# Splitting the contraction of out_proj into two row tiles of TensorE, in a Mamba-style vision tower

## The chip, the core and the metric

The kernel runs on one core of a Trainium2 chip as one program. The metric is the device time of that core in microseconds (us): three runs of the kernel before gave 650.6, 650.9 and 646.48 us, the median is 650.6 us.

## What is computed

The reference is a one-layer tower over 128 images. Only the middle third matters here:

```python
tokens = patches @ W.T + b ; h = concat(cls, tokens) * pos_embed      # K = 2352, 64 patches an image
xy_p = layernorm(h) @ in_proj_w.T                                     # 128 channels: v (64) and hs (64)
v, hs = silu(dwconv3(v)), silu(dwconv3(hs))
x_dbl = hs @ hs_proj_w.T ; dt, B, C = split(x_dbl)                    # 8, 8 and 8 columns
delta = softplus(dt @ dt_proj_w.T + 2 * dt_proj_b)
y = selective_scan(hs, delta, -exp(A_log), B, C) + hs * D             # 8 states
z = concat([v, y], -1)                                                # 64 + 64 channels
h = h + z @ out_proj_w.T                                              # out_proj and the residual add
h = h + moe(layernorm(h))                                             # top-1 of 6 experts, 128 -> 512 -> 128
```

All arrays are float32. The change touches the line with `z @ out_proj_w.T` and the residual add.

## The kernel before

The 128 images are cut into 16 chunks of 8 (`G = 16`). Everything before the experts is a software pipeline of 19 periods (`for c in range(PERIODS)`, L439 for TensorE, L888 for VectorE, L605 for ScalarE, L297 for the DMA queue of SyncE). Period c multiplies the patches of chunk c, does the front of chunk c-1 (norm, in_proj, convolution, the projections to dt, B and C), the scan of chunk c-2 and the outputs of chunk c-3 (the sum over states, out_proj, residual, transpose to rows). After the periods comes the expert phase, 75 tiles of 128 tokens.

**TensorE** has a hand-written order (L439 to L458). The 19 contraction tiles of the patch product (`tok_ktile`, L333, and the 48-row remainder L341) are its backbone, 512 columns each; between them stand, at fixed places, `front` at t = 2 (L372, L377), `variance` at t = 5 (L385), `out_proj` at t = 7 (L409), `project` at t = 13 (L397, L398) and `rows` at t = 14 (L417). Every float32 matmul of the program appears in the trace as two matmul instructions with a weight load each, so the 4 matmuls of out_proj are 8 instructions.

**The two halves.** The 8 images of a chunk are 512 columns of 128 channels in `h`. After in_proj they are folded: partitions 0 to 63 hold 64 channels of images 0 to 3, partitions 64 to 127 the same channels of images 4 to 7. `vu[:, k % 3, 0, :]` is v and `vu[:, k % 3, 1, :]` is y in that layout. So out_proj needs for half 0 only partitions 0 to 63 and for half 1 only 64 to 127. The four weights `wo[:, 2 * half + i, :]` are 128 rows high, with zeros in the rows of the other half (L1030, L1031); the kernel before contracts all 128 rows. Both halves go to the PSUM bank `psO` (256 columns each). The banks `psO` and `psR` (`ps6` and `ps7`) are used by `rows` as well, which puts the transposed tokens into them (L416), and `copy_rows` of ScalarE empties them (L582). out_proj(k) waits for both of these copies of the chunk before (`s_hrow`, 2k).

**Column tiles.** L377 and L385 already write 64 output partitions each and alternate between the lower and the upper 64 (`psI[CH * half:CH * half + CH, ...]`), with all 128 rows contracted.

**VectorE** does in a period: `evacuate` (L699), `outputs` (L713, L717, L721), `normalise` (L728), `conv` (L739, L743), `residual` (L751), `inputs` (L708), `scan` (L756), `softplus`, `stats`. In period 11 it also does the routing of the first 32 token tiles (L812 to L886), and the patches of period 12 wait for that.

**The SP queue** issues all loads in program order (L297 to L306). The patches of a chunk are six slots of 768 KB (`load_slot`, L274) and a remainder of 96 KB (L269), each reloaded as soon as TensorE has used it. After slot 2 the queue stores B and C of the chunk (`store_bc`, L280: it waits for ScalarE's copy L560 of `project`), after slot 3 it reads them back spread over 64 partitions (`spread_bc`, L289, two transfers of 1040 KB), and then come slots 4 and 5. Slot 4 is first used at t = 12, just before `project`. ScalarE's queue fills a scratch tensor with 512 KB in each of the periods 1 to 10 (L515).

Of the kernel before, what the change touches and what calls it, by code (L numbers as in the profile page):

```python
# [16 lines left out]
L = NP * NP + 1  # L17
LP = L - 1
# [4 lines left out]
CH = D // 2  # L23
# [11 lines left out]
HW = HB * LP  # L35
# [31 lines left out]
def tower(nc, x_main, x_rem, w_main, w_rem, early, late, w1, w2, consts, out):  # L67
    ctx = ExitStack()
    with ctx:
        def sb(name, shape, dt=F32):  # L70
            return ctx.enter_context(nc.sbuf_tensor(name, shape, dt))

        def sem(name):
            return ctx.enter_context(nc.semaphore(name))
# [13 lines left out]
        wo = par2[:, Q_WO:Q_WO + 4 * D].rearrange("p (a b) -> p a b", a=4)  # L88
# [21 lines left out]
        hb = sb("hb", [128, 4, CW])  # L110
# [4 lines left out]
        vu = sb("vu", [128, 3, 2, FW])  # L115
# [12 lines left out]
        h2T = sb("h2T", [128, CW])  # L128
# [19 lines left out]
        psX, psI, psZ, psB, psO, psR = ps[2:8]  # L148
# [20 lines left out]
        def by_image(flat, width):  # L169
            return flat.rearrange("p (b l) -> p b l", l=width)  # L170
# [51 lines left out]
        s_h2 = sem("s_h2")  # L222
# [101 lines left out]
        def _(pe):  # L324
# [75 lines left out]
            def out_proj(k):  # L400
                pe.wait_ge(s_zy, k + 1)
                if k >= 1:
                    pe.wait_ge(s_hrow, 2 * k)
                if k == ROUTE_AT - 2:
                    pe.wait_ge(s_rank_out, 1)
                for half in range(2):
                    for i in range(2):
                        src = by_image(vu[:, k % 3, i, :], L)[:, :, 1:L]
                        m = pe.matmul(by_image(psO[:, HW * half:HW * half + HW], LP), wo[:, 2 * half + i, :], src,  # L409
                                      start=(i == 0), stop=(i == 1))  # L410
                m.then_inc(s_op, 1)

# [26 lines left out]
            for c in range(PERIODS):  # L439
                for t in range(KT):  # L440
                    if c == 0 and t == 9:
                        setup_1()
                    if c == 0 and t == 14:
                        setup_2()
                    if t == 2 and live(c - 1):
                        front(c - 1)
                    if t == 5 and live(c - 1):
                        variance(c - 1)
                    if t == 7 and live(c - 3):
                        out_proj(c - 3)  # L450
                    if t == 13 and live(c - 1):
                        project(c - 1)
                    if t == 14 and live(c - 3):
                        rows(c - 3)
                    if t == 17 and c == ROUTE_AT:
                        ranks(0, c - 2)
                    if c < G:
                        tok_ktile(c, t)  # L458
# [192 lines left out]
        def _(dve):  # L651
# [39 lines left out]
            for kind in range(2):  # L691
                i = nc.vector.tensor_tensor(vh[:, kind, :, 1], psI[:, kind * HB:kind * HB + HB], r_cls[:, :], ALU.mult)
# [54 lines left out]
            def residual(k):  # L747
                dve.wait_ge(s_op, k + 1)
                if k >= 1:
                    dve.wait_ge(s_tr, 2 * k)  # L750
                nc.vector.tensor_tensor(h2T[:, :], psO[:, :], hb[:, k % 4, :], ALU.add).then_inc(s_h2, 1)  # L751

            def scan(k):
                dr()
# [133 lines left out]
            for c in range(PERIODS):  # L888
                if live(c - 1):
                    evacuate(c - 1)  # L890
                if live(c - 3):
                    outputs(c - 3)
                if live(c - 1):
                    normalise(c - 1)
                    conv(c - 1)
                if c == ROUTE_AT:
                    route_mask(0)
                if live(c - 3):
                    residual(c - 3)
                if live(c - 2):  # L900
                    inputs(c - 2)
                    scan(c - 2)
                if live(c - 1):
                    if c == 1:
                        dve.wait_ge(s_b2, 1)
                    softplus(c - 1)
                if live(c - 3):
                    stats(c - 3)
                if c == ROUTE_AT:
                    route_gate(0)  # L910
                    route_slots(0)
# [135 lines left out]
```

## Time and profile before

| | |
|---|---|
| median of three runs | 650.6 us (646.48 to 650.9) |
| the profiled execution, its own time | 647.33 us |
| its span, first to last instruction | 645.5 us |
| mean granted TensorE clock, share of 2.4 GHz | 0.938 |
| busy: TensorE, VectorE, ScalarE, GpSimd | 85%, 65%, 39%, 24% |
| periods 0 to 18 | up to about 449 us of the span |
| expert phase | about 451 us to the end |

Busy shares are means over stages with different limits. Read for each stage which engine never pauses and which wait ends last. A period is read off as the distance between two starts of L397 on TensorE; L397 stands at the same place (t = 13) in every period.

### The profile page before, as it was taken

To read this page: it belongs to the slowest core of one execution; us is meant where nothing else is said; L and a number is where in the kernel's file an instruction comes from. 1 tells how busy PE (TensorE), PEld (TensorE's weight loads), DVE (VectorE), ACT (ScalarE), POOL (GpSimd) and SP (SyncE) were. 2 spreads that over 40 slices of the span, in tenths; PEclk is the share of its full clock that TensorE was granted. 3 is DMA by queue.
4 is the path that set the end of the run, shared out by engine and by line. 5 is a ranking of instruction groups with operands and counts; after the bars stand their busy time and mean duration, and the time that the engine had idled before them with its cause. 6 is when DMAs were issued, how large, how long until landed. Compare 5 with 4: busy or idle time off the path is not lost.

```text
span 645.5 us, 8609 instructions
## 1 busy us (share of the span) xinstructions
PE 549.4 (85%) x2466; PEld 333.4 (52%) x2466; DVE 422.6 (65%) x819; ACT 253.7 (39%) x526; POOL 152.9 (24%) x144
## 2 busy tenths in 40 slices
PE   6899989999999999994999997334689575999992
PEld 2343344454444444451544443223689565999992
DVE  1124767977887887789779789975664332555550
ACT  0144434445444443442444444501534222455550
POOL 0000000000000000002888100000137777645452
PEclk9999989999999999996999999656879979999997
DMA  9959999999999999998699997830012222322210
GB/s 342 394 197 277 340 309 266 350 326 269 347 322 282 336 337 274 294 346 233 205 274 323 337 258 170 283 82 0 18 40 74 66 71 76 93 64 75 65 58 12
DMA packets 36733, 136.97 MB, mean 212 GB/s; under 512 B 6631, under 2 KB 17691, under 8 KB 34385
## 3 DMA queue, kind: packets, MB, share of 16 engines
q1 hardware_dynamic: 29552, 120.53, 60.8%
q0 software_dynamic: 4480, 8.87, 4.3%
q10 hardware_dynamic: 2656, 7.03, 3.0%
q8 instruction: 22, 0.36, 0.2%
q14 instruction: 23, 0.18, 0.1%
HBM read 121.72 MB, written 15.34 MB: 212 GB/s over the span
## 4 chain that ended last, share of the span: by engine, by line
PE 49%; DMA 22%; DVE 9%; POOL 7%; issue 5%; DVEq 3%; SPq 1%; ACT 1%; ACTq 1%; POOLq 0%
PE ps L333 23%; DMA ring<-x_main 14%; PE ps L475 7%; PE ps L485 6%; DMA bc_scratch<-bcs 5%; POOL expert_scratch L956 5%; PE ps L409 3%; POOL tokens_out L971 3%; DVEq L653 3%; DMA par<-late 2%; PE ps L377 2%; PE ps L398 1%; PE ps L341 1%; PE ps L372 1%; PE ps L417 1%
## 5 line engine op out<-in xcount | busy, mean ns | idle before, releaser
L333 PE MATMUL ps<-ring,wt 128*128 128x512 f32 x576 | 272.1, 609 | 12.0 <-DMA wt<-w_main 6.0
L333 PEld LDWEIGHTS ps<-ring,wt 128*128 128x128 f32 x576 | 105.3, 192 | 135.9 <-issue 115.3
L956 POOL DMA_INDIRECT expert_scratch<-hrow,slot x65 | 79.1, 1217 | 320.5 <-DVE slot L886 301.0
L971 POOL DMA_INDIRECT tokens_out<-ring x75 | 73.6, 981 | 162.7 <-DVE ring L931 148.8
L475 PE MATMUL ps<-xe,w1e 128*128 128x128 f32 x600 | 83.4, 284 | 0.0
L485 PE MATMUL ps<-ring,hid 128*128 x600 | 83.0, 283 | 0.0
L475 PEld LDWEIGHTS ps<-xe,w1e 128*128 128x128 f32 x600 | 77.0, 201 | 0.0
L485 PEld LDWEIGHTS ps<-ring,hid 128*128 128x128 f32 x600 | 75.7, 198 | 0.7 <-issue 0.2
L756 DVE TENSOR_TENSOR_SCAN dB<-dA,dB 128x2080 f32<-128x2080 f32 x16 | 71.9, 4492 | 1.5
L575 ACT ACTIVATE dA<-delta,acol 128x256 f32<-128x256 f32 x128 | 52.8, 494 | 30.2 <-DVE delta L768 30.2
L641 ACT ACTIVATE hid<-ps 128x512 f32<-128x512 f32 x75 | 44.8, 598 | 41.8 <-PE ps L475 41.7
L926 DVE COPY w1e<-ring 128x512 f32 x75 | 35.4, 471 | 34.1 <-PE ps L475 27.1
L409 PE MATMUL ps<-vu,par 128*128 128x256 f32 x128 | 34.1, 414 | 27.4 <-DVE vu L721 27.4
L635 ACT ACTIVATE xe<-ps,par 128x128 f32<-128x128 f32 x75 | 27.6, 368 | 62.7 <-PE ps L467 62.6
L919 DVE TENSOR_SCALAR xnr<-ring 128x128 f32<-128x128 f32 x75 | 26.5, 353 | 33.2 <-DMA ring<-expert_scratch 32.6
L467 PE MATMUL ps<-cst,xnr 128*128 128x128 f32 x75 | 22.4, 299 | 28.2 <-DVE xnr L919 28.1
L409 PEld LDWEIGHTS ps<-vu,par 128*128 128x128 f32 x128 | 26.2, 208 | 38.0 <-DVE vu L721 28.5
L708 DVE TENSOR_TENSOR dB<-du,bcr 128x2080 f32<-128x2080 f32 x16 | 37.3, 2330 | 11.0 <-DMA bcr<-bc_scratch 10.4
L717 DVE TENSOR_TENSOR hC<-hC 128x1040 f32<-128x1040 f32 (+2 forms) x48 | 38.0, 791 | 3.9
L931 DVE SCALAR_TENSOR_TENSOR ring<-ps,ring 128x128 f32<-128x128 f32 x75 | 26.1, 348 | 20.9 <-PE ps L485 20.9
L728 DVE TENSOR_TENSOR vh<-ps,rs 128x256 f32<-128x256 f32 x32 | 12.1, 419 | 40.5 <-ACT rs L541 40.5
L713 DVE TENSOR_TENSOR hC<-dB,bcr 128x2080 f32<-128x2080 f32 x16 | 37.2, 2325 | 1.5
(147 smaller groups left out, 463.1 us busy)
## 6 DMA issues: line engine op xcount, KB each, us to landing
ring<-x_main SPq DMA_DIRECT2D x96, 768.0 KB, 12.8
bcr<-bc_scratch SPq DMA_DIRECT2D x32, 1040.0 KB, 11.1
ring<-expert_scratch SPq DMA_DIRECT2D x75, 69.0 KB, 1.9
expert_scratch<-w1e ACTq DMA_DIRECT2D x10, 512.0 KB, 4.9
ring<-w SPq DMA_DIRECT2D x2, 1536.0 KB, 13.2
ring_rem<-x_rem SPq DMA_DIRECT2D x16, 96.0 KB, 15.9
tokens_out<-ring POOLq DMA_INDIRECT x75, 2.3
wt<-w_main ACTq DMA_DIRECT2D x6, 192.0 KB, 9.4
```

The costliest lines, as they stand in the source:

```text
L333: m = pe.matmul(psT[c % 2][:, :], wt[:, t, :], ring[:, t // SK, (t % SK) * CW:(t % SK + 1) * CW], start=(t == 0), stop=False)
L409: m = pe.matmul(by_image(psO[:, HW * half:HW * half + HW], LP), wo[:, 2 * half + i, :], src, start=(i == 0), stop=(i == 1))
L475: m = pe.matmul(ps[2 + a % 2][:, c * 128:c * 128 + 128], w1e[:, a % 2, c * 128:c * 128 + 128], xe[:, a % 2, :], start=True, stop=True)
L485: m = pe.matmul(ps[4 + a % 2][:, 0:D], hid[:, a % 2, c * 128:c * 128 + 128], w2_sb[:, ds(e + c * D, D)], start=(c == 0), stop=(c == 3))
L575: i = nc.scalar.activation(by_image(by_state(dA[:, :])[:, n, :], L)[:, :, 1:L], by_image(delta[:, :], L)[:, :, 1:L], ACT.Exp, scale=acol[: ...
L641: nc.scalar.activation(hid[:, a % 2, :], ps[2 + a % 2][:, :], ACT.Gelu).then_inc(s_hid, 1)
L708: nc.vector.tensor_tensor(by_state(dB[:, :]), du[:, :].rearrange("p (o f) -> p o f", o=1).broadcast_to([128, NS, FW]), by_state(bcr[:, k % ...
L713: nc.vector.tensor_tensor(hC[:, :], dB[:, :], bcr[:, k % 2, NS * FW:2 * NS * FW], ALU.mult).then_inc(s_hc, 1)
L717: nc.vector.tensor_tensor(hC[:, 0:w * FW], hC[:, 0:w * FW], hC[:, w * FW:2 * w * FW], ALU.add)
L756: nc.vector.tensor_tensor_scan(dB[:, :], dA[:, :], dB[:, :], 0.0, ALU.mult, ALU.add).then_inc(s_scan, 1)
L956: nc.gpsimd.indirect_dma_start(out=xsd, out_offset=bass.IndirectOffsetOnAxis(ap=slot[:, t:t + 1], axis=0), in_=hrow[:, t, :], in_offset=No ...
L971: nc.gpsimd.indirect_dma_start(out=out.rearrange("b l d -> (b l) d"), out_offset=bass.IndirectOffsetOnAxis(ap=x[:, O_TK:O_TK + 1].bitcast( ...
```

## The change

In `out_proj` the 128-row contraction becomes one over the 64 rows of the half: weights and data are sliced to partitions 0 to 63 or 64 to 127. The loops are exchanged, so that the matmuls alternate between the two row tiles, and half 1 goes to bank `psR` in place of the second half of `psO`. The residual add, which read 512 columns of `psO`, becomes two operations of 256 columns, one from each bank, with one semaphore increment behind the second. The waits are the same ones, at the same places. The class tokens' out_proj (`class_out`, L421) stays as it was.

```diff
@@ -403,10 +403,11 @@
                     pe.wait_ge(s_hrow, 2 * k)
                 if k == ROUTE_AT - 2:
                     pe.wait_ge(s_rank_out, 1)
-                for half in range(2):
-                    for i in range(2):
-                        src = by_image(vu[:, k % 3, i, :], L)[:, :, 1:L]
-                        m = pe.matmul(by_image(psO[:, HW * half:HW * half + HW], LP), wo[:, 2 * half + i, :], src,
+                for i in range(2):
+                    for half, dst in enumerate((psO, psR)):
+                        r = slice(CH * half, CH * half + CH)
+                        src = by_image(vu[r, k % 3, i, :], L)[:, :, 1:L]
+                        m = pe.matmul(by_image(dst[:, 0:HW], LP), wo[r, 2 * half + i, :], src,
                                       start=(i == 0), stop=(i == 1))
                 m.then_inc(s_op, 1)
 
@@ -748,7 +749,10 @@
                 dve.wait_ge(s_op, k + 1)
                 if k >= 1:
                     dve.wait_ge(s_tr, 2 * k)
-                nc.vector.tensor_tensor(h2T[:, :], psO[:, :], hb[:, k % 4, :], ALU.add).then_inc(s_h2, 1)
+                for half, src in enumerate((psO, psR)):
+                    r = slice(HW * half, HW * half + HW)
+                    i = nc.vector.tensor_tensor(h2T[:, r], src[:, 0:HW], hb[:, k % 4, r], ALU.add)
+                i.then_inc(s_h2, 1)
 
             def scan(k):
                 dr()
```

TensorE's program around out_proj of one period, before (`ps6` is `psO`, `ps7` is `psR`; the line is that of the kernel, and every matmul here is two instructions of the trace):

```order
L385 MATMUL ps2<-sq,one_d 64x256 x2
L333 MATMUL ps0<-ring,wt 128x512 x2
L409 MATMUL ps6<-vu,par2 128x256 x4
L333 MATMUL ps0<-ring,wt 128x512 x6
L397 MATMUL ps5<-vu,lhs_bc 32x260
```

And with the change:

```order
L385 MATMUL ps2<-sq,one_d 64x256 x2
L333 MATMUL ps0<-ring,wt 128x512 x2
L410 MATMUL ps6<-vu,par2 128x256
L410 MATMUL ps7<-vu,par2 128x256
L410 MATMUL ps6<-vu,par2 128x256
L410 MATMUL ps7<-vu,par2 128x256
L333 MATMUL ps0<-ring,wt 128x512 x6
L397 MATMUL ps5<-vu,lhs_bc 32x260
```

The four matmuls stand at the same place in the period; they now alternate between the two banks, and so between the two row tiles. VectorE's program around the residual add, with the change (before, there is one row `L751 TENSOR_TENSOR h2T<-ps,hb 128x512` in the place of the L754 row):

```order
L744 SCALAR_TENSOR_TENSOR cv<-vh,par,cv 128x260 x4
L754 TENSOR_TENSOR h2T<-ps,hb 128x256 x2
L709 TENSOR_TENSOR dB<-du,bcr 128x2080
L760 SCALAR_TENSOR_TENSOR dB<-dA,dB 128x2080
```

Nothing else moves on any engine.

## Rows read from the trace of the kernel before

**Rows 1.** The page: busy share in 40 slices of 16.1 us, and DMA sizes.
```profile
DMA  9959999999999999998699997830012222322210
...
ring<-x_main SPq DMA_DIRECT2D x96, 768.0 KB, 12.8
bcr<-bc_scratch SPq DMA_DIRECT2D x32, 1040.0 KB, 11.1
```

**Rows 2.** Stretches: from:to, length, busy us (count) of each engine, PEclk, DMA share, GB/s.
```profile
116.17:282.49 166.32, 164.58 (x505) 75.39 (x505) 136.50 (x219) 75.29 (x156) 0.00 (x0) 1.00 1.00 312
...
341.29:365.76 24.47, 23.65 (x74) 10.73 (x73) 20.12 (x31) 10.70 (x22) 14.24 (x9) 1.00 0.97 314
365.76:389.14 23.38, 23.38 (x73) 10.82 (x73) 19.32 (x31) 10.69 (x22) 0.00 (x0) 1.00 0.95 290
```

**Rows 3.** Stretches inside a period, same columns.
```profile
148.40:159.00 10.60, 10.60 (x38) 5.09 (x37) 8.17 (x14) 3.41 (x7) 0.00 (x0) 1.00 0.97 209
...
189.00:195.00 6.00, 6.00 (x19) 2.71 (x18) 5.60 (x15) 3.96 (x11) 0.00 (x0) 1.00 1.01 416
```

**Rows 4.** Timeline of TensorE, period 14: start, length, what, count, wait before.
```profile
364.70 1.13 PE L333 MATMUL ps<-ring,wt 128*128 128x512 f32 x2 [0.82 <-DMA ring<-x_main]
...
375.98 1.08 PE L377 MATMUL ps<-hb,win_c 128*64 128x256 f32 x8
377.00 2.84 PE L333 MATMUL ps<-ring,wt 128*128 128x512 f32 x6
379.77 0.65 PE L385 MATMUL ps<-sq,one_d 128*64 128x256 f32 x4
380.35 1.98 PE L333 MATMUL ps<-ring,wt 128*128 128x512 f32 x4
382.17 1.89 PE L409 MATMUL ps<-vu,par 128*128 128x256 f32 x8
383.90 5.31 PE L333 MATMUL ps<-ring,wt 128*128 128x512 f32 x12
389.14 0.62 PE L397 MATMUL ps<-vu,lhs_bc 128*32 128x260 f32 x2
```

**Rows 5.** Timeline of TensorE and its loads: the rows matmuls, period 14.
```profile
367.72 0.88 PEld L417 LDWEIGHTS ps<-iw,h2T 128*128 128x128 f32 x7 [0.24 <-issue]
```

**Rows 6.** Timeline, the tail, periods 17 and 18.
```profile
423.06 3.78 PE L409 MATMUL ps<-vu,par 128*128 128x256 f32 x8 [12.78 <-DVE vu L721]
426.88 0.69 DVE L751 TENSOR_TENSOR h2T<-ps,hb 128x512 f32<-128x512 f32 x1 [3.87 <-PE ps L409]
427.63 2.16 PE L417 MATMUL ps<-iw,h2T 128*128 128x134 f32 x8 [0.78 <-DVE h2T L751]
...
441.43 3.78 PE L409 MATMUL ps<-vu,par 128*128 128x256 f32 x8 [11.65 <-DVE vu L721]
...
446.00 1.18 PE L417 MATMUL ps<-iw,h2T 128*128 128x134 f32 x8 [0.78 <-DVE h2T L751]
...
447.75 1.08 PE L426 MATMUL ps<-zcls,par 128*128 128x64 f32 x8 [0.57 <-ACT hrow L582]
```

**Rows 7.** A stretch of the tail, columns as in Rows 2.
```profile
445.00:446.00 1.00, 0.22 (x2) 0.01 (x1) 0.69 (x1) 0.00 (x0) 0.00 (x0) 0.71 0.00 0
```

**Rows 8.** Timeline of period 12 at half clock.
```profile
303.92 1.91 PE L377 MATMUL ps<-hb,win_c 128*64 128x256 f32 x8
...
305.76 2.84 PE L333 MATMUL ps<-ring,wt 128*128 128x512 f32 x6
```

**Rows 9.** Timeline of period 12, VectorE.
```profile
310.30 0.76 DVE L728 TENSOR_TENSOR vh<-ps,rs 128x256 f32<-128x256 f32 x2 [2.83 <-ACT rs L541]
```

**Rows 10.** Timeline of TensorE, period 3: its longest wait for a patch load.
```profile
90.14 1.66 PE L333 MATMUL ps<-ring,wt 128*128 128x512 f32 x2 [2.51 <-DMA ring<-x_main]
```

**Rows 11.** Stretches (columns of Rows 2) after that wait, and the period it falls in.
```profile
90.00:94.00 4.00, 3.86 (x7) 1.55 (x8) 3.91 (x2) 0.00 (x0) 0.00 (x0) 0.57 1.00 375
...
91.73:116.17 24.44, 24.44 (x73) 11.34 (x72) 19.78 (x31) 10.69 (x22) 0.00 (x0) 0.95 0.98 301
```

## The prediction, on record before the changed kernel ran

> **What bounds the kernel now.** I read the slices first [rows 1]: in the periods the DMA engines are busy at nearly ten tenths almost throughout, until slice 27. Then the stretches [rows 2]. From 116.17 to 282.49 us, seven periods, TensorE works 164.58 of 166.32 us and the DMA share is 1.00: two resources are full at once. A period takes 166.32 / 7 = 23.76 us on the mean, and 23.38 us where TensorE never waits (365.76 to 389.14).
>
> Which of the two gives the 23.76? DMA work of a period: two spreads of 1040 KB and six slots of 768 KB [rows 1]. While a spread runs, the engines are full at 209 GB/s for 10.60 us; while slots run, at 416 GB/s [rows 3]. Six slots and the 96 KB remainder are 4704 KB = 4.82 MB, at 416 GB/s 11.6 us; the scratch fill of 512 KB in periods 1 to 10 another 1.3 us. Sum 10.6 + 11.6 + 1.3 = **23.5 us**, against 23.76 us measured. So up to period 11 the periods are paced by DMA, with TensorE 0.4 us behind it. Without the fill (periods 12 to 15) DMA needs 22.2 us and the scatters of GpSimd, and TensorE is mostly the pace; one wait for slot 4 of 0.82 us remains in period 14 [rows 4].
>
> In the last periods no patches are multiplied. There TensorE sits idle 12.78 and 11.65 us until VectorE gives y, runs out_proj at half clock in 3.78 us, and VectorE waits for it 3.87 us, twice [rows 6]. This is the one place where out_proj alone is waited for.
>
> **The change, part by part.**
>
> *TensorE's block in the stream.* out_proj is 8 instructions from 382.17 to 383.90, 1.73 us [rows 4], or 0.216 us each. No row shows two row tiles. The nearest rows are the column tiles: L377 is also 8 instructions of 256 columns, in alternating tiles, and takes 375.98 to 377.00, 1.02 us. But a change of tile shape costs its neighbours too. The 6 instructions of L333 between two column-tiled blocks take 2.77 us, 377.00 to 379.77; the 12 behind out_proj take 5.24 us (383.90 to 389.14) with a narrower block behind them only; the 4 ahead of out_proj 1.82 us. With 0.427 us each (512 columns, twice the 0.2135 of 256) these are 2.56 + 0.21, 5.12 + 0.12 and 1.71 + 0.11: about 0.11 us for each side of L333 that borders on another shape. The new block makes two such borders more: 0.22 us.
>
> The weight loads are the second doubt: L377 loads 64 columns, out_proj 128. Seven loads of 128 columns follow one another in 0.88 us at L417 [rows 5], 0.126 us each, with 8 of them 1.0 us. If loads of two row tiles don't overlap, the block is 1.0 + some 0.1 = 1.1 to 1.2 us instead of 1.02. I take 1.1, as L417 has the same load. Saving: 1.73 - 1.1 - 0.22 = **0.4 us a period**. Bounds: above, halves fully side by side, 1.73 - 0.87 = 0.86 us with no border; below, no overlap at all, 1.73 + 2 x 0.22 for borders inside and out, 0.44 us dearer.
>
> The borders are what the Trainium skill warns of ("TensorEngine Tiling (Array Packing)", Key Properties: changing the mode drains TensorE). Trace and rule agree on that, at the 0.11 us a side just read. Another rule speaks for more: "TensorE: Matmul & The Clock Gate", Part 3, has the tiles of a pack start about 4 ns apart, so that two row tiles would halve the block; by it the saving before borders would be 0.86 us and the sum below some 2 us larger.
>
> *Periods 3 to 11.* TensorE's 0.4 us lies beside DMA work that goes on at share 1.00. What is late next is slot 4: its wait grows by what TensorE saves. Worth: between 0 and 166.32 - 7 x 23.5 = 1.8 us. I take 0.5 us, near the lower end, since the DMA share has no hole.
>
> *Periods 12 to 15.* Four blocks of 0.4 us. The one wait of 0.82 us in period 14 [rows 4] can swallow two of them, unless loads start earlier too, as slots are freed earlier. Range 0.4 to 1.6 us, I take 1.0 us: the period behind that wait has none [rows 2].
>
> *The tail.* At half clock out_proj takes 3.78 us [rows 6]. L377 at half clock takes 303.92 to 305.76, 1.84 us [rows 8]; with the longer loads I take 2.05 us. Saving 3.78 - 2.05 = 1.73 us, twice: **3.5 us**, all on the path (VectorE waits, nothing else). Period 16 gives nothing: VectorE reaches the residual late there by its own work. But in period 18 the 3.8 us of work brought the clock up at about 445.3 us [rows 7], so that L417 (1.18 us against 2.16 us in period 17) and L426 (1.08 us) behind it ran at full clock [rows 6]. With 2.05 us of work it may rise later. Price: 0.98 us for L417 and as much for L426 and the last transpose, 0 to 2 us; I take **0.9 us**.
>
> *The residual in two.* L751 takes 0.69 us [rows 6]; two operations of 128x256 with a PSUM operand, L728, take 0.76 us together [rows 9]. +0.07 us a period. Where VectorE has slack (136.50 of 166.32 us busy [rows 2]) that is free; it is paid in period 11, where the routing makes VectorE the pace, and in periods 16 to 18: 4 x 0.07 = 0.3 us. Bounds 0 and 4 x 0.15. The wait for psR costs nothing, as the wait for both copies stood there before.
>
> *Sum.* -0.5 - 1.0 - 3.5 + 0.9 + 0.3 = **-3.8 us**, 0.6%. The expert phase moves forward as it is. From the profiled execution's 647.33 us that gives 643.5 us. The median, 650.6 us, is 3.3 us above that execution, so from it the sum gives 646.8 us; the three runs lie at both levels. I forecast 645.5 us, between the two.
>
> **The rivals.**
>
> *A. DMA is no floor* (chance 0.12). If the pauses in the slots' arrival are only TensorE's own releases coming late, each of about 13 periods gives its 0.4 to 0.6 us: 5.2 to 8, with the tail's 2.3 us 7.5 to 10 us: about 640 us. For it: SP's queue does wait for slots. Against it: the 23.5 us from the rates, and share 1.00.
>
> *B. No overlap of row tiles, and each alternation costs a border* (chance 0.08; the slower side). Weight loads for the other tile may not be fetched ahead, or the second tile may wait for the first. Then the 4 matmuls alternate with up to 4 borders of 0.22 us: 1.73 + 0.9 + 0.22 = 2.85 us, 1.1 us more a period. TensorE would need 24.5 us, 0.7 us over DMA's 23.76: 7 x 0.7 + 4 x 1.1 = 9.3 us, and at half clock 2 x 0.9 us in the tail, total 11 us: 658 us. It decides as soon as the block costs over 0.4 us more than now. For it: no row tiles in this trace. Against it: column tiles alternate in 1.02 us.
>
> *C. No overlap, but no extra borders* (chance 0.15). The halves are right but serial, 8 x 0.216 us as now, plus 0.22 us at the sides. Periods to 11 hide most of it, periods 12 to 15 pay 0.9 us, the tail 0.3 us, plus 0.3 us for VectorE: +1 to +2 us, about 649 us. In this case the change does not do what it says.
>
> *D. The clock* (chance 0.07). With TensorE faster, its wait for slot 4 grows. A wait of 0.82 us leaves the clock up [rows 4]; after the wait of 2.51 us [rows 10] it stood at 0.57 for 4 us and the period took 24.44 us, 1.06 us over 23.38 [rows 11]. If waits of 1.5 us did this in 5 of the periods, up to 5 us would be given back where DMA has no slack: 648 us, no change.
>
> **How the numbers follow.** The forecast has chance 0.58, A 0.12, B 0.08, C 0.15, D 0.07. The range from 640.5 to 652 us takes in the forecast from either base (643.5 and 646.8, each with about 2.5 us of the bounds above), C and D, and part of A; B and the far end of A are left out. A measurement of this kernel can tell about 1%, 6.5 us, from no change. Faster by over 1%: most of A and the upper end of the forecast's own range, 0.2. Within 1%: 0.71. Slower by over 1%: B and a little of C, 0.09.
>
> **What the profile of the changed kernel would show.** The block of out_proj in the stream at 1.0 to 1.2 us, with its instructions in overlapping pairs; L333 ahead of it and behind it longer by 0.1 us each. The stretch of seven periods still at about 166 us, with more wait for slot 4 and the DMA share still 1.00; if it shrinks by over 2 us, A holds. out_proj in periods 17 and 18 at about 2 us, and VectorE's wait for it down from 3.87 to about 2.1 us. L417 in period 18 at about 2 us if the clock stays down. The two residual operations at 0.76 us. The forecast is wrong if the block isn't shorter than 1.5 us, or if the seven periods get shorter by what TensorE saves.

## The result, and the profile after

The changed kernel takes 648.21 us (median of 20 runs, 644.6 to 650.81) against 650.81 us of the kernel before (median of 20 runs on the same chips). The ratio is 0.995, with a 95% interval from 0.9931 to 0.997: faster by 0.3 to 0.7%, 2.0 to 4.5 us, about 3.2 at the middle. The profiled execution took 645.37 us, span 643.6 us.

From the page of the changed kernel, TensorE's granted clock and the DMA share in the 40 slices (the second answers to [rows 1]), then the two groups of the change (line, engine, operation; busy us, mean ns of one; idle before):

```profile
PEclk9999989999999999996999999555879999999997
DMA  9959999999999999998699997830012222322210
...
L410 PE MATMUL ps<-vu,par 64*128 64x256 f32 x128 | 21.0, 452 | 27.1 <-DVE vu L722 27.1
...
L410 PEld LDWEIGHTS ps<-vu,par 64*128 64x128 f32 x128 | 12.5, 211 | 39.1 <-DVE vu L722 28.1
```

The DMA row is the same digit for digit. out_proj (now L410) is still 128 instructions, busy 21.0 us in place of 34.1 us before.

The timeline of TensorE in period 14, columns as in [rows 4] (there, the lines from 375.98 on belong to period 15; the block is the same in both):

```profile
354.58 1.98 PE L333 MATMUL ps<-ring,wt 128*128 128x512 f32 x4
356.49 1.13 PE L410 MATMUL ps<-vu,par 64*128 64x256 f32 x8
357.56 4.56 PE L333 MATMUL ps<-ring,wt 128*128 128x512 f32 x10
363.10 1.13 PE L333 MATMUL ps<-ring,wt 128*128 128x512 f32 x2 [0.99 <-DMA ring<-x_main]
```

The block goes from 356.49 to 357.56, 1.07 us. The four instructions ahead of it take 1.91 us in place of 1.82. And ten patch instructions later stands a wait of 0.99 us for slot 4.

Stretches of the changed kernel, columns as in [rows 2]: the seven periods from period 4, periods 12 to 15, and a piece of the tail behind out_proj of period 18.

```profile
114.82:281.08 166.26, 161.86 (x506) 68.82 (x505) 136.80 (x225) 75.30 (x156) 0.00 (x0) 1.00 1.00 312
317.07:387.08 70.01, 69.02 (x218) 29.63 (x217) 58.95 (x94) 32.07 (x66) 31.95 (x22) 1.00 0.95 290
441.00:444.00 3.00, 2.32 (x9) 2.04 (x10) 0.81 (x5) 0.79 (x2) 0.00 (x0) 0.50 0.00 0
```

TensorE works 2.7 us less in the seven periods (161.86 against 164.58), and they take 166.26 us against 166.32: in this pair nothing is gained. The stretch from project of period 12 to that of period 15 holds three out_projs; it takes 70.01 us against 71.24 (317.90 to 389.14 before). The tail, timeline as in [rows 6]:

```profile
421.42 2.08 PE L410 MATMUL ps<-vu,par 64*128 64x256 f32 x8 [12.38 <-DVE vu L722]
423.54 0.76 DVE L754 TENSOR_TENSOR h2T<-ps,hb 128x256 f32<-128x256 f32 x2 [2.18 <-PE ps L410]
424.36 2.15 PE L418 MATMUL ps<-iw,h2T 128*128 128x134 f32 x8 [0.86 <-DVE h2T L754]
...
438.17 2.08 PE L410 MATMUL ps<-vu,par 64*128 64x256 f32 x8 [11.66 <-DVE vu L722]
...
441.10 2.15 PE L418 MATMUL ps<-iw,h2T 128*128 128x134 f32 x8 [0.86 <-DVE h2T L754]
443.83 1.94 PE L427 MATMUL ps<-zcls,par 128*128 128x64 f32 x8 [0.58 <-ACT hrow L583]
```

out_proj takes 2.08 us in place of 3.78 [rows 6]. From its start to the start of rows there are 2.93 us in place of 4.57, about 1.64 us less, twice. But rows in period 18 now runs at half clock, 2.15 us, where it had 1.18, and the class tokens 1.94 us, where they had 1.08.

### The profile page after: what moved, and what is told of

It reads as the page before. It is cut to its first block, busy times and chain, and to the rows that moved or that the text cites. A ratio compares the mean times of both kernels' runs of the same rounds, so it can differ in the third digit from the quotient of the medians.

```text
span 643.6 us, 8625 instructions
## 1 busy us (share of the span) xinstructions
PE 542.7 (84%) x2466; PEld 320.0 (50%) x2466; DVE 422.6 (66%) x835; ACT 253.9 (39%) x526; POOL 150.9 (23%) x144
## 4 chain that ended last, share of the span: by engine, by line
PE 44%; DMA 28%; DVE 9%; POOL 7%; issue 4%; DVEq 3%; SPq 1%; ACT 1%; ACTq 1%; POOLq 0%
PE ps L333 18%; DMA ring<-x_main 18%; PE ps L476 8%; PE ps L486 7%; DMA bc_scratch<-bcs 7%; POOL expert_scratch L960 4%; DVEq L654 3%; DMA par<-late 2%; POOL tokens_out L975 2%; PE ps L398 1%; PE ps L410 1%; SPq L289 1%; PE ps L397 1%; PE ps L377 1%; PE ps L418 1%
## 5 line engine op out<-in xcount | busy, mean ns | idle before, releaser
L960 POOL DMA_INDIRECT expert_scratch<-hrow,slot x65 | 77.2, 1188 | 320.0 <-DVE slot L890 300.5
L410 PE MATMUL ps<-vu,par 64*128 64x256 f32 x128 | 21.0, 452 | 27.1 <-DVE vu L722 27.1
L410 PEld LDWEIGHTS ps<-vu,par 64*128 64x128 f32 x128 | 12.5, 211 | 39.1 <-DVE vu L722 28.1
```

The costliest lines, as they stand in the source:

```text
L410: m = pe.matmul(by_image(dst[:, 0:HW], LP), wo[r, 2 * half + i, :], src, start=(i == 0), stop=(i == 1))
L960: nc.gpsimd.indirect_dma_start(out=xsd, out_offset=bass.IndirectOffsetOnAxis(ap=slot[:, t:t + 1], axis=0), in_=hrow[:, t, :], in_offset=No ...
```

## The experiments

Two stretches are compared in all of them: the **seven periods** (start of project in period 4 to that in period 11) and the **tail** (start of project in period 16 to the first transposition of the experts). In the first pair of profiles the tail is 44.29 us before (407.07 to 451.36) and 43.61 after. Ratios are against the kernel before in runs on the same chip. With full loads they lie close together and most of their intervals overlap, so the argument rests on stretches of the profiles, and each profile is one execution.

### Only the tail, only the head

The new loops and the two residual operations stand under `k >= 14` in the tail-only kernel (out_proj in periods 17 and 18) and under `k < 14` in the head-only one; the code of before stands under `else`. Cut from the edit against before, with the lines left out marked:

```diff
-                for half in range(2):
+                if k >= 14:
                     for i in range(2):
...
+                        for half, dst in enumerate((psO, psR)):
+                            r = slice(CH * half, CH * half + CH)
...
+                else:
+                    for half in range(2):
+                        for i in range(2):
...
```

> The change for chunks 14 and 15 alone (the two out_projs of periods 17 and 18, which VectorE waits for); all others as before. Theory M (the gain lies in periods 12 to 15 and in the tail, and the clock takes part of the tail's back): the starts of TensorE's project up to period 15 stand as in the kernel before; out_proj in periods 17 and 18 takes 2.08 us in place of 3.78, VectorE waits 2.2 us in place of 3.87, and rows in period 18 runs at half clock, 2.15 us in place of 1.18, if the clock stays down; net 0.5 to 1.5 us faster than before (0.1 to 0.2%). Rival H (the gain is all in the stream of patches): no gain, 0 +- 0.5 us. Rival T (the tail is the whole gain): 3 us faster, 0.5%.

Measured: 647.42 us, ratio 0.9945 (0.992 to 0.9971).

> The change for chunks 0 to 13 alone; the two out_projs of the tail as before. Theory M: seven periods from period 4 to period 11 take 166.3 us as before, within 0.3; the three periods from 12 to 15 take 70.0 us in place of 71.2; the tail with its full clock in period 18 is kept; net 1 to 2 us faster than before (0.2 to 0.3%). Rival H: 3 us faster, as much as the whole change (0.5%). Rival T: no difference.

Measured: 648.73 us, ratio 0.9959 (0.9931 to 0.9987).

The tail alone gave 0.5%, which is what rival T expected and more than I had; the head alone gave 0.4%. The intervals overlap each other and the whole change, so they don't divide the gain. The profile of the head-only kernel is the telling one. Its tail is the old code; the row of that stretch, columns as in [rows 2], and its timeline of TensorE (L417 is the old out_proj here, L425 is rows):

```profile
407.58:454.43 46.85, 17.37 (x54) 12.68 (x55) 32.11 (x49) 9.99 (x25) 0.00 (x0) 0.57 0.36 96
...
423.99 3.78 PE L417 MATMUL ps<-vu,par 128*128 128x256 f32 x8 [12.68 <-DVE vu L729]
428.55 1.18 PE L425 MATMUL ps<-iw,h2T 128*128 128x134 f32 x8 [0.78 <-DVE h2T L765]
442.36 3.78 PE L417 MATMUL ps<-vu,par 128*128 128x256 f32 x8 [12.62 <-DVE vu L729]
446.92 2.15 PE L425 MATMUL ps<-iw,h2T 128*128 128x134 f32 x8 [0.78 <-DVE h2T L765]
```

46.85 us, where the same code took 44.29 us in the first profile of before. In this execution rows ran at full clock in period 17 (1.18 us) and at half clock in period 18 (2.15 us), the other way round than in [rows 6]. The full clock in period 17 gains nothing: the next out_proj starts 18.37 us behind this one in both, as it waits for VectorE. Behind period 18 it counts: from that out_proj to the first transposition of the experts it is 12.07 us here and 9.93 in the first profile of before. With the tail-only kernel the stretch is 43.17 us. So the tail's old code had been read at 2.6 us under another execution of itself. The seven periods are 167.86 us in the tail-only kernel (old blocks) and 166.82 in the head-only one; the expectations had put both at 166.3, and missed by 1.5 and 0.5 us.

### The kernel before and the changed one once more

No edit; each again, for a second profile.

> The kernel before once more, for a second profile and as a measure of noise. If the full clock in period 18 of the first profile was luck of that execution, rows of period 18 takes 2.15 us here and the stretch from project in period 16 to the first transposition of the experts is 46.8 us in place of 44.3; if it belongs to the kernel, 44.3 again. Ratio 1.000 within 0.003.

Measured: 652.57 us, ratio 1.0011 (0.9976 to 1.0045). Timeline of TensorE in its period 18:

```profile
444.16 3.78 PE L409 MATMUL ps<-vu,par 128*128 128x256 f32 x8 [11.65 <-DVE vu L721]
448.72 2.16 PE L417 MATMUL ps<-iw,h2T 128*128 128x134 f32 x8 [0.78 <-DVE h2T L751]
451.45 1.94 PE L426 MATMUL ps<-zcls,par 128*128 128x64 f32 x8 [0.58 <-ACT hrow L582]
```

Its stretches, the seven periods and the tail:

```profile
115.96:283.80 167.84, 165.10 (x506) 75.23 (x505) 136.92 (x219) 75.28 (x156) 0.00 (x0) 1.00 1.00 311
409.14:456.24 47.10, 17.73 (x54) 12.92 (x55) 32.66 (x50) 10.00 (x25) 0.00 (x0) 0.54 0.37 97
```

out_proj is the same 3.78 us long, at the same distance behind the same waits, but here the clock did not come up behind it: rows takes 2.16 us and not 1.18, the class tokens 1.94 and not 1.08. The tail is 47.10 us. The full clock there in the first profile belonged to that execution, not to the kernel; what decides it from one execution to the next stays open.

> The changed kernel once more, on the same chip as the other runs of this group, for the comparison with them. 0.995 of before within 0.003. Tail from project in period 16 to the first transposition of the experts 43.6 us again; the seven periods 166.3 us within 1.5; periods 12 to 15 between 70.0 and 71.0 us, if no patch load comes late.

Measured: 648.36 us, ratio 0.9958 (0.9929 to 0.9986). Seven periods 166.83 us, periods 12 to 15 70.18 us, tail 43.60 us: as expected within 0.6 us. Against like (clock down in both) the tail's gain is 47.10 - 43.60 = 3.5 us in this pair, two times 1.64 and a little.

### The order of the loops

```diff
-                for i in range(2):
-                    for half, dst in enumerate((psO, psR)):
+                for half, dst in enumerate((psO, psR)):
+                    for i in range(2):
```

> The changed kernel with the loops of out_proj exchanged back: same row tiles, same two banks, but both matmuls of half 0 first, then both of half 1 (4 instructions on one row tile, then 4 on the other). If tiles overlap because neighbours in program order lie on different tiles (theory M): the block in the stream grows from 1.07 to about 1.5 to 1.75 us plus 0.1 us at each neighbour, and to over 3 us at half clock in the tail; about 1.5 us slower than the changed kernel, and not faster than before by more than 1 us. If the engine finds the overlap by itself (rival): the block stays at 1.07 us and at 2.08 us in the tail. If only the number of rows counts (rival): also 1.07 us.

Measured: 648.74 us, ratio 0.997 (0.9941 to 0.9999). Timeline of TensorE in period 15:

```profile
383.99 1.98 PE L333 MATMUL ps<-ring,wt 128*128 128x512 f32 x4
385.90 1.14 PE L410 MATMUL ps<-vu,par 64*128 64x256 f32 x8
386.97 5.42 PE L333 MATMUL ps<-ring,wt 128*128 128x512 f32 x12
```

And in period 18:

```profile
443.41 2.09 PE L410 MATMUL ps<-vu,par 64*128 64x256 f32 x8 [11.65 <-DVE vu L722]
```

1.07 us and 2.09 us, as with alternating loops: my theory expected 1.5 to 1.75 and over 3 us, and fell. Four matmul instructions on one tile followed by four on the other overlap as well as alternating ones. The records show it inside the block too: in both kernels the eight instructions start two at a time, about 0.01 us apart, and a new pair every 0.216 us behind the first. The alternation in the change is not what gives the gain.

### One row tile only

Both halves take partitions 0 to 63, so half 1's share of out_proj is left out.

```diff
                         r = slice(CH * half, CH * half + CH)
+                        r = slice(0, CH)
```

> The changed kernel, but all four matmuls of out_proj lie on one row tile: half 1 too takes partitions 0 to 63 (so half 1's share of out_proj is left out, its sum comes from rows that are zero weights). Same number of rows, two banks, one tile. Theory P (two different row tiles run side by side, whatever their order in the program): with one tile only, nothing overlaps, the block in the stream is 8 x 0.2135 + 0.2 = 1.9 us and about 3.8 us at half clock. Rival R (half as many rows make the two instructions of a float32 matmul run side by side, also on one tile): the block stays at 1.07 us and 2.08 us. The remainder of the patches, 48 rows, speaks for P: its two instructions of 512 columns take 1.05 us, no less than those of 128 rows.

Measured, one execution: 655.16 us against 650.92 us of before, whose own executions reach 656.39, so the total tells nothing; the tail has the clock down. Timeline:

```profile
383.98 1.98 PE L333 MATMUL ps<-ring,wt 128*128 128x512 f32 x4
385.89 1.99 PE L411 MATMUL ps<-vu,par 64*128 64x256 f32 x8
387.81 4.56 PE L333 MATMUL ps<-ring,wt 128*128 128x512 f32 x10
...
445.93 3.78 PE L411 MATMUL ps<-vu,par 64*128 64x256 f32 x8 [11.65 <-DVE vu L723]
```

385.89 to 387.81 is 1.92 us, and 3.78 us in the tail. Half as many rows on one tile give nothing; the block is 0.19 us longer than with 128 rows. The two banks alternate here as in the change, so they aren't what makes the overlap. What overlaps is two different row tiles, and the engine finds the pair in either order of these eight instructions. Whether both tiles could write one bank, which would spare the second residual operation, was not tried.

### Is DMA the floor?

From the second chunk on only half of each patch slot is loaded; the rest of the patches is left out.

```diff
-                sp.dma_start(ring[:, s, :], x_main[c, s]).then_inc(s_slot[s], 16)
+                w = SK * CW if c == 0 else SK * CW // 2
+                sp.dma_start(ring[:, s, 0:w], x_main[c, s][:, 0:w]).then_inc(s_slot[s], 16)
```

> The kernel before, but from the second chunk on only the first half of each of the six patch slots is loaded (the other half keeps the columns of the chunk before, so the tokens of later chunks are computed from stale patches); the work of every engine stays the same. DMA work of a period falls by 2.36 MB, 5.7 us at 416 GB/s. Theory M (DMA at 23.5 us a period is the pace up to period 11, TensorE at 23.38 stands just behind): TensorE never waits for slot 4 and the seven periods take 7 x 23.38 = 163.7 us; 12 to 15 take 70.1 us; 3 to 6 us faster than before. Rival A (DMA is no floor): the seven periods stay at 166 to 168 us.

> The changed kernel with the same halved patch loads (tokens of later chunks are computed from stale patches). Theory M: without the DMA pace each block's whole saving of 0.46 us shows: seven periods 7 x 22.92 = 160.4 us, 3.3 us less than with halved loads and 128 rows; periods 12 to 15 take 68.8 us; altogether 12 x 0.46 = 5.5 us from the stream and 3.3 us from the tail, 8 to 9 us or 1.3% under the kernel before with halved loads, where the change saves 0.4 to 0.5% with full loads. Rival A: the same saving as with full loads, 3 us.

Measured: 643.59 us (ratio 0.9876, 0.9838 to 0.9915) with 128 rows, 633.43 us (0.9731, 0.9691 to 0.9772) with row tiles. Stretches of the first, the seven periods and periods 12 to 15:

```profile
112.26:275.93 163.67, 163.67 (x505) 75.72 (x504) 137.18 (x219) 75.28 (x156) 0.00 (x0) 1.00 0.78 218
311.70:381.85 70.15, 70.15 (x218) 32.46 (x217) 59.13 (x91) 32.09 (x66) 32.73 (x21) 1.00 0.75 202
```

The same stretches with row tiles:

```profile
109.99:270.41 160.42, 160.42 (x506) 69.32 (x505) 137.21 (x225) 75.29 (x156) 0.00 (x0) 1.00 0.81 223
306.83:375.58 68.75, 68.75 (x218) 29.71 (x217) 59.02 (x94) 32.07 (x66) 31.96 (x22) 1.00 0.76 206
```

163.7 and 160.4, 70.1 and 68.8 had been expected. TensorE is busy all the time now, the DMA share has room (0.75 to 0.81), and each block gives its whole 3.25 / 7 = 0.46 us. That the seven periods give 3.25 us here and 0.06 to about 0.8 us with full loads is what DMA hides, and rival A, by which the blocks' savings would show with full loads too, falls. Whether it is the bytes alone or also the order of the loads in SP's queue, halved loads don't tell apart, as they shorten both. The kernel before gained 5.5 to 10.5 us by its ratio, more than the 3 to 6 expected.

The medians differ by 643.59 - 633.43 = 10.2 us, more than the 8 to 9 expected, but not all of that is the edit's. Of the 10.7 us between the two profiled spans, 3.25 + 1.40 lie in the stream, 3.01 in the tail (46.60 and 43.59 us), 2.27 before period 4, where at most two blocks stand, and 1.42 behind the tail, where the edit changes nothing; 0.65 us are lost from period 11 to 12.

### Keeping the clock up

```diff
+            def warm(n):
+                for _ in range(n):
+                    pe.matmul(psT[1][:, :], wt[:, 0, :], wt[:, 1:5, :].rearrange("p a b -> p (a b)"), start=True, stop=True)
+
             for c in range(PERIODS):
                 for t in range(KT):
+                    if c == G and t == 7:
+                        warm(3)
+                    if c == G and t == 13:
+                        warm(3)
+                    if c > G and t == 7:
+                        warm(9 if c == G + 1 else 11)
+                        pe.wait_ge(s_hc, c - 2)
+                        warm(3)
...
             class_out()
+            warm(1)
```

> The changed kernel with added matmuls whose result nobody reads (512 columns of the patch weights into a free bank), placed where TensorE waits for VectorE in periods 16 to 18: 3 before out_proj and 3 before project in period 16, 9 and 11 of them in periods 17 and 18, 3 more once VectorE has multiplied by C, 1 before the experts. Theory M (the half clock of the tail takes the gain back): the granted clock stays at 1.0 in the tail; out_proj takes 1.1 us there, rows of period 18 1.1 us, the class tokens' matmuls 1.1 us in place of 1.94; 4 to 6 us faster than the changed kernel, 7 to 9 us faster than before (1.1 to 1.4%). Rival (what follows the tail has its own pace, or the added matmuls are late and delay out_proj): within 1 us of the changed kernel, or slower.

Measured: 645.77 us, ratio 0.9898 (0.9863 to 0.9933). The stretch of its tail:

```profile
411.64:451.20 39.56, 32.09 (x108) 15.78 (x109) 32.22 (x51) 10.00 (x25) 0.00 (x0) 1.00 0.43 114
```

Timeline of TensorE in period 18:

```profile
443.85 1.14 PE L410 MATMUL ps<-vu,par 64*128 64x256 f32 x8 [0.33 <-DVE vu L735]
445.84 1.18 PE L418 MATMUL ps<-iw,h2T 128*128 128x134 f32 x8 [0.86 <-DVE h2T L767]
447.60 1.08 PE L427 MATMUL ps<-zcls,par 128*128 128x64 f32 x8 [0.57 <-ACT hrow L596]
```

The granted clock is 1.00 (2.4 GHz) in the whole tail, which takes 39.56 us, 4.0 us less than 43.60. Work that nobody reads made the tail faster. Over the whole kernel it is 1.0% faster than before (0.7 to 1.4%), a little under the 1.1 to 1.4% expected; the change alone is 0.3 to 0.7% faster. Its profiled execution lost some in period 14, where a patch load came late (timeline of TensorE):

```profile
368.15 1.66 PE L333 MATMUL ps<-ring,wt 128*128 128x512 f32 x2 [3.33 <-DMA ring<-x_main]
```

> The kernel before with the same added matmuls in the tail as in the kernel with the clock kept up, so out_proj stays on 128 rows. Theory M: at full clock the two out_projs of the tail take 1.9 us in place of 3.8, and what follows is at full clock too: 5 to 7 us faster than before (0.8 to 1.1%), and 1 to 3 us slower than the changed kernel with the same matmuls (0.9898 of before), as at full clock the row tiles save only 0.7 us twice. Rival (clock is no cost of the tail): no difference to before.

Measured: 645.18 us, ratio 0.9914 (0.9883 to 0.9945). The tail is 40.20 us, 6.9 us less than the 47.10 us of the kernel before with its clock down. Timeline of TensorE in period 18:

```profile
445.83 1.99 PE L409 MATMUL ps<-vu,par 128*128 128x256 f32 x8 [0.33 <-DVE vu L734]
448.60 1.18 PE L417 MATMUL ps<-iw,h2T 128*128 128x134 f32 x8 [0.78 <-DVE h2T L764]
```

From out_proj to rows there are 2.77 us (445.83 to 448.60) against 1.99 us with row tiles (443.85 to 445.84), 0.8 us a time. The two kernels' ratios can't be told apart. So in the tail, row tiles and a clock kept up draw on the same cost: with the clock up, the two blocks give 1.6 us and not two times 1.64. The stretches themselves differ by less, 40.20 against 39.56 us: this kernel's starts later, 18.45 us behind project of period 15 in place of 17.92, and gets to out_proj of period 17 sooner. From project of period 15 on the difference is 1.2 us.

### More of it

In period 12 (`c == ROUTE_AT + 1`, t = 2) 10 more such matmuls into bank `psX`, ahead of `front`:

```diff
+                    if c == ROUTE_AT + 1 and t == 2:
+                        pe.wait_ge(s_r, ROUTE_AT)
+                        warm(10, psX)
```

> The changed kernel with the added matmuls of the tail and 10 more in period 12, where TensorE waits 10 us for VectorE's routing. Theory M (clock): in period 12 the matmul with the centring matrix takes 1.0 us in place of 2.07 and the in_proj block 1.02 in place of 1.84; the interval from project in period 11 to project in period 12 falls from 35.4-36.3 to 33.5-34.3 us; total 5 to 7 us under the changed kernel, 0.986 to 0.989 of before. Rival: what TensorE gains in period 12 is waited for again at a patch load in period 13 or 14, so the total stays at 0.990.

Measured: 645.29 us, ratio 0.9909 (0.9879 to 0.994). The interval from period 11 to 12 fell to 34.05 us (282.81 to 316.86), as the theory had it. Then, in the timeline of TensorE, period 14:

```profile
364.32 1.13 PE L333 MATMUL ps<-ring,wt 128*128 128x512 f32 x2 [2.36 <-DMA ring<-x_main]
```

Periods 12 to 15 took 71.91 us, 1.9 us more than 70.01. That is what the rival expected: the time won is waited for at slot 4. The ratio agrees, as there is no gain over the kernel without these ten. But it isn't shown to be the cause: the kernel without the ten took 74.43 us in the same stretch of its profile, with the late load of 3.33 us. And this profile lost 1.9 us in another place, its tail, which took 41.43 us in place of 39.56. There the clock fell in spite of the added matmuls; the row of the tail, that of its last 4.13 us, and the class tokens:

```profile
406.70:448.13 41.43, 35.01 (x109) 16.82 (x109) 32.22 (x51) 9.98 (x25) 0.00 (x0) 0.92 0.41 108
...
444.00:448.13 4.13, 3.69 (x13) 2.07 (x13) 1.88 (x10) 0.84 (x3) 0.00 (x0) 0.58 0.00 0
...
443.95 1.33 PE L427 MATMUL ps<-zcls,par 128*128 128x64 f32 x8 [0.58 <-ACT hrow L599]
```

So the same added matmuls held the clock at 1.00 in two profiled tails and not in the third.

## Why the prediction came out as it did

The forecast of 645.5 us was 2.7 us under the measured median, inside its range; the sum had -3.8 us from the median, the measured ratio gives -2 to -4.5 us. That the sum is so near is in part luck, as the last item says. Step by step:

- **The block in the stream**: 1.1 us forecast, 1.07 measured; borders of 0.11 us a side forecast, 0.09 ahead (1.91 against 1.82) and 0.11 behind (5.35 against 5.24). Saving 0.4 forecast, 0.46 measured with DMA relieved. Right. The weight loads of 128 columns, for which I had added 0.08 us, are 0.05 us at most: 1.07 us against the 1.02 of L377. Rival C, no overlap, falls with this block.
- **Why it overlaps**: rival B feared a border at each alternation, and the expectation of the loop order rested on alternation being needed. Both are refuted: order makes no difference to these eight instructions, two different tiles are the condition.
- **Periods 3 to 11**: 0.5 us forecast; 0.06 us in the first pair. Over all executions with full loads, 128-row blocks gave 166.32, 167.86, 168.51 and 167.84 us in the seven periods, row tiles 166.26, 166.82, 167.66, 166.12, 166.83 and 167.28: means of 167.6 and 166.8, 0.8 us apart with a scatter of 2. The size is not settled better than 0 to 1.8, the bounds given. That DMA takes the rest is shown by the halved loads: 163.67 and 160.42. The 23.5 us that I added up for DMA are a little short: TensorE with row tiles needs 22.92 us a period by the halved loads, and still the periods take 166.8 / 7 = 23.8 us.
- **Periods 12 to 15**: 1.0 forecast for four blocks; the stretch holds three, and gave 1.23 in the first pair (71.24 to 70.01), 1.0 in the second (71.15 to 70.18). A late load of 3.33 us can hide it altogether (74.43 us). Over all executions, 128-row blocks gave 71.24, 72.49, 71.24 and 71.15 us, row tiles without matmuls added in period 12 70.01, 70.60, 70.98, 74.43 and 70.18: means 0.3 us apart. The fourth block, in period 12, gave nothing that the scatter lets through: from project of period 11 to that of 12 the first take 36.0 us on the mean, and so do the second.
- **The tail's two out_projs**: 2.05 us forecast, 2.08 measured. Right.
- **The clock behind them**: here a step missed. I charged the change 0.9 us (0 to 2) for a clock that it might no longer bring up. Against the first profile it was 2.2 us, over the upper bound: rows 0.97, class tokens 0.86, the last transposition 0.33. But the full clock I took as the kernel's was one execution's. In the second profile of before, in the head-only kernel and in the kernel before with halved loads it stays down in the same place of the same code; one in four has it up. With row tiles it stayed down in all five profiled tails without added matmuls. Where the clock is down on both sides the term is zero and the tail gives 3.3 us (46.85 us, the mean of the three, against 43.52). Over all four it gives 2.7 us, so the term is 0.6 us on the mean, as far as four profiles tell. My 0.9 came near that by a wrong road. A small slip beside it: [rows 7], read as a mixture of half and full clock, puts the rise at 445.6 us and not 445.3.
- **Rival D, the clock in the stream**: waits for slot 4 of up to 1.63 us left the granted clock at 1.00 in the seven periods. Behind the longer wait of period 3, 2.02 us, it fell all the same, and the next period took 24.56 us in place of 22.92. But the kernel before pays this too [rows 11]. The row of the changed kernel:

```profile
90.00:94.00 4.00, 4.00 (x9) 1.84 (x9) 3.60 (x1) 1.52 (x4) 0.00 (x0) 0.57 1.00 391
```

- **The residual in two**: 0.07 us forecast each time, 0.07 measured (0.76 against 0.69).
- **The first pair's spans**, 645.5 and 643.6 us: 1.35 us are there by period 4 already (116.17 against 114.82), mostly since slot 4 of period 3 landed 0.9 us earlier, though issued at the same time. 0.06 us come in the seven periods, 1.23 in periods 12 to 15, 0.68 in the tail. 0.58 us are lost from period 11 to 12 (35.99 against 35.41), 0.84 us behind the tail; of these only the 0.07 us of the residual can be put down to the edit, and the other executions scatter by more (35.40 to 36.61 us from period 11 to 12, either code). So this pair's 1.9 us, a little under the interval of the ratio, are not its working.
- **The sum**: with the means over the profiles it is 0.8 + 0.3 + 2.7 = 3.8 us, an estimate whose terms scatter by one or two us each. It fits the measured 2 to 4.5 us, as mine did, but with less from periods 12 to 15 than forecast, and a little more from periods 3 to 11 and from the tail. The total can't tell these ways of adding up apart.

The Trainium skill's statement that MATMULs are strict FIFO without reordering ("TensorE: Matmul & The Clock Gate", Part 3) would have made the unalternated loops nearly serial; here they are not, 1.07 us against 1.92 us on one tile, and the measurement decides. The Trainium skill also gives the span of a pack as one matmul's duration plus about 4 ns for each further tile ("TensorE: Matmul & The Clock Gate", Part 3). For two row tiles that is about half, and within the block the trace agrees: a pair starts every 0.216 us where one instruction did before, and four pairs are 0.87 us, half of 1.73; the other 0.2 us of the 1.07 lie at the block's first and last pair.

## What to carry to other kernels

In this kernel row tiles paid only with two different tiles in flight, whether their four and four instructions alternated or not, and each block of another shape cost its neighbours about 0.1 us a side. A saving on an engine that shares the pace with DMA is worth its full size only where DMA has room; halve the loads once and look. Before costing a change by an isolated block at half clock, look at a second execution: what the clock does behind it may be luck, and matmuls without use that keep it up can be worth as much as the edit.

## What the hardware showed that was not expected

- Four 64-row matmul instructions on one tile followed by four on the other took 1.07 us, as did the alternating ones; on one tile 1.92 us.
- The same program, with the same 3.78 us of matmuls after 11.65 us of waiting in period 18, had the clock at 2.4 GHz behind them in one execution (tail 44.29 us) and at 1.2 GHz in another (47.10 us). The head-only kernel, with 12.62 us of waiting before the same matmuls, had it at 1.2 GHz there, and at 2.4 GHz behind the ones in period 17.
- After a wait of 2.02 us for a patch load the granted clock fell (0.57 from 90.00 to 94.00 us, changed kernel), after waits of 2.51 and 3.33 us too. After one of 2.36 us, in the kernel with the ten matmuls more, it stood at 1.00 from 364.00 to 368.00 us. The length of the wait alone doesn't decide it.
- 33 matmuls without use (66 instructions, at 0.427 us each about 28 us), most of them in time in which TensorE only waited, took 4.0 us off the tail.
